# GpSimd makes the low part of q in the context/output stage

**Profiler page.** One profiled execution on the slowest core, in us unless ns is written; L12 is line 12 of the kernel. 1 busy time (PEld: TensorE's weight loads), 2 busy tenths in 40 slices (PEclk: granted clock), 3 DMA queues, 4 the chain that ended last, 5 costly groups with the idle time before them and its releaser, 6 DMA issues.

```text
span 2625.8 us, 39174 instructions
## 1 busy us (share of the span) xinstructions
PE 2518.7 (96%) x13516; PEld 2132.5 (81%) x13516; DVE 1365.5 (52%) x2886; ACT 658.5 (25%) x1108; POOL 438.4 (17%) x338
## 2 busy tenths in 40 slices
PE   6999989999999899699999999999999999999998
PEld 5999978879999788588788788788788788787886
DVE  5666679976666699843342442432432432432432
ACT  2222223322122233222321322312312322322222
POOL 0000002210000022212222222122221222212222
PEclk9999989999999899899999999999999999999999
DMA  4101112221110322232332333332431422412423
GB/s 154 64 32 64 48 30 92 96 89 48 48 64 32 98 96 93 91 97 38 76 81 45 86 69 61 80 62 53 102 57 36 110 53 40 123 33 46 117 38 43
DMA packets 95873, 182.75 MB, mean 70 GB/s; under 512 B 20768, under 2 KB 20768, under 8 KB 95776
## 3 DMA queue, kind: packets, MB, share of 16 engines
q0 software_dynamic: 28992, 68.71, 14.9%
q1 hardware_dynamic: 66784, 112.57, 13.1%
HBM read 112.83 MB, written 68.42 MB: 69 GB/s over the span
## 4 chain that ended last, share of the span: by engine, by line
PE 83%; DVE 9%; issue 4%; DMA 1%; DVEq 1%; SPq 1%; ACT 0%; POOL 0%; ACTq 0%; POOLq 0%
PE ps L948 26%; PE ps L950 26%; PE ps L949 26%; PE ps L1126 2%; DVE work L805 2%; DVE thr L731 1%; DVE xo L832 1%; PE ps L964 1%; DVE k_lo L821 1%; DVE mark L721 1%; DMA xq<-in_L_attn_x_dram 1%; DVE cand L717 1%; DVE rden L811 1%; PE ps L1116 1%; DVE rden L809 0%
## 5 line engine op out<-in xcount | busy, mean ns | idle before, releaser
L950 PE MATMUL ps<-xi_hi,w_lo 128*128 128x512 f32 x1024 | 402.0, 393 | 16.8 <-issue 16.8
L948 PE MATMUL ps<-w_hi,h_hi 128*128 128x512 f32 x1024 | 410.6, 401 | 0.0
L948 PE MATMUL ps<-xi_hi,w_hi 128*128 128x512 f32 x1024 | 403.9, 394 | 1.7 <-DVE xi_lo L894 1.6
L949 PE MATMUL ps<-xi_lo,w_hi 128*128 128x512 f32 x1024 | 402.3, 393 | 0.0
L950 PE MATMUL ps<-w_hi,h_lo 128*128 128x512 f32 x1024 | 401.0, 392 | 0.0
L949 PE MATMUL ps<-w_lo,h_hi 128*128 128x512 f32 x1024 | 400.0, 391 | 0.0
L424 POOL DMA_INDIRECT out_dram<-y,idx x128 | 213.0, 1664 | 1062.0 <-ACT y L548 1023.3
L920 DVE CAST h_hi<-hf 128x512 fp32r<-128x512 f32 x256 | 110.0, 430 | 457.2 <-ACT hf L531 457.2
L531 ACT ACTIVATE hf<-ps 128x512 f32<-128x512 f32 x256 | 153.1, 598 | 525.1 <-PE ps L950 525.1
L894 DVE TENSOR_TENSOR xi_lo<-ps,xi_hi 128x512 fp32r<-128x512 f32 x132 | 90.9, 689 | 304.8 <-ACT xi_hi L517 304.8
L948 PE MATMUL ps<-wq_hi,xT_hi 128*128 128x256 f32 (+2 forms) x768 | 248.0, 323 | 0.5 <-ACT qT L469 0.5
(11 more groups left out here) (150 smaller groups left out, 4230.6 us busy)
## 6 DMA issues: line engine op xcount, KB each, us to landing
w_raw<-in_L_ffn_w_dram SPq DMA_DIRECT2D x18, 2048.0 KB, 9.9
normed_rows<-xn SPq DMA_DIRECT2D x34, 512.0 KB, 3.0
xq<-in_L_attn_x_dram SPq DMA_DIRECT2D x33, 512.0 KB, 3.9
xo<-in_L_attn_x_dram SPq DMA_DIRECT2D x64, 256.0 KB, 2.7
out_dram<-xo SPq DMA_DIRECT2D x64, 256.0 KB, 2.0
qT<-in_L_attn_W_qkv_dram SPq DMA_DIRECT2D x3, 1024.0 KB, 7.6
out_dram<-y,idx POOLq DMA_INDIRECT x128, 4.9
rows<-normed_rows,idx POOLq DMA_INDIRECT x96, 3.8
```

What stands on the lines that cost most here:

```text
L948: nc.tensor.matmul(dst, a_hi, b_hi, start=start, stop=False, skip_group_check=True)
L949: nc.tensor.matmul(dst, a_hi, b_lo, start=False, stop=False, skip_group_check=True)
L950: return nc.tensor.matmul(dst, a_lo, b_hi, start=False, stop=stop, skip_group_check=True)
```

**Old kernel.**

| | us |
|---|---|
| time, median of 3 runs (lowest, highest) | 2623.97 (2622.67, 2626.57) |
| span of the profiled execution | 2625.8 |
| busy in the span: TensorE (PE) / VectorE (DVE) / ScalarE (ACT) / GpSimd (POOL) | 2518.7 / 1365.5 / 658.5 / 438.4 |
| 400 to 525 us of it, in the first context/output stage (125 us): PE / DVE / ACT / POOL busy | 119.11 / 116.32 / 37.94 / 28.52 |
| `xo` loads (64, SyncE queue), median from issue to landing | 2.7 |
| stores of `xo` (64, SyncE queue), median from issue to landing | 2.0 |

**Computes.**

```python
xn = _layernorm(x, axis=-1)                      # x: (2, 4096, 512)
x = x + _L0_attn_ref(xn, ...) + _L0_ffn_ref(xn, ...)

def _L0_attn_ref(x, W_qkv, b_qkv, W_out, b_out): # 16 heads of 32
    q, k, v = jnp.split(x @ W_qkv + b_qkv, 3, axis=-1)
    ...
    q_prime, k_prime = relu(q), relu(k)          # cos_w, sin_w: weights by position
    kv_cos = jnp.einsum('bhld,bhle->bhde', k_prime * cos_w, v)
    kv_sin = jnp.einsum('bhld,bhle->bhde', k_prime * sin_w, v)
    context = q_cos @ kv_cos + q_sin @ kv_sin    # per head
    norm = q_cos . k_cos_sum + q_sin . k_sin_sum
    output = context / (norm[..., None] + EPS)
    return output @ W_out + b_out

def _L0_ffn_ref(x, choice_w, w1, w2):            # 8 experts, each picks its 1024 tokens of a batch
    probs = softmax(x . choice_w)
    G, I = top_k(probs per expert, k)
    x_mlp = silu(x[I] @ w1) @ w2
    return zeros.at[b_idx, I].add(G[..., None] * x_mlp)
```

**Change tried.** GpSimd computes `q_lo`, which VectorE did. VectorE made the low part of tile t+1 in its step t, ahead of the context of tile t. GpSimd has it in the same loop as the bias add on the residual rows: the low part of tile t+1, then the bias add of tile t.

```diff
@@ gpsimd
             with pool.Fori(0, B) as b:
-                with pool.Fori(0, NT // 2) as j:
+                def q_lo(t, par):
+                    pool.wait_ge(q_hi_ready, b * NT + t + 1)
+                    nc.gpsimd.tensor_tensor(q_part(vv_lo, par), qT[:, :, bass.ds(t * P, P)],
+                                            q_part(vv_hi, par).bitcast(F32), ALU.subtract).then_inc(q_ready, 1)
+
+                def res(j, par):
+                    pool.wait_ge(xo_in[par], (b * (NT // 2) + j + 1) * 16)
+                    nc.gpsimd.tensor_tensor(xo[:, par, :], xo[:, par, :], bo[:, :], ALU.add).then_inc(res_ready, 1)
+
+                q_lo(0, 0)
+                with pool.Fori(0, NT // 2 - 1) as j:
                     for par in range(2):
-                        n = b * NT + j * 2 + par
-                        pool.wait_ge(xo_in[par], (b * (NT // 2) + j + 1) * 16)
-                        nc.gpsimd.tensor_tensor(xo[:, par, :], xo[:, par, :], bo[:, :], ALU.add).then_inc(res_ready, 1)
+                        q_lo(j * 2 + (par + 1), 1 - par)
+                        res(j, par)
+                q_lo(NT - 1, 1)
+                for par in range(2):
+                    res(NT // 2 - 1, par)
@@ vector
-                def q_lo(t, par):
-                    dve.wait_ge(q_hi_ready, b * NT + t + 1)
-                    nc.vector.tensor_tensor(q_part(vv_lo, par), qT[:, :, bass.ds(t * P, P)],
-                                            q_part(vv_hi, par).bitcast(F32), ALU.subtract).then_inc(q_ready, 1)
-
-                q_lo(0, 0)
                 softmax_end()
@@ vector, step(t, par)
-                    if not isinstance(t, int) or t < NT - 1:
-                        q_lo(t + 1, 1 - par)
                     if not isinstance(t, int) or t < NT:
                         o = work[:, 1, :, :]
```

**After the run.** Change in run time: +5.0%.

The changed kernel takes 2754.56 us (2753.68 to 2754.97, four runs) against 2625.27 us for the kernel before, measured beside it: 1.0495 times as long, with a 95% interval of 1.048 to 1.051. The forecast was 2700 us, with a range of 2670 to 2728 us. The span of the profiled execution went from 2625.8 to 2753.0 us.

What follows compares the result with a forecast made beforehand. VectorE was taken to bound the context/output stage at 11.13 us per two tiles. The change would close a cycle of some 13.85 us, 2.72 us more, over 28 pairs 76 us: forecast 2700 us, range 2670 to 2728 us.

Steps and rivals of the forecast that it cites:

- VectorE sets the pace before the change: Context/output stage: VectorE takes 11.13 us per two tiles; the 0.69 us per tile taken from it vanishes in its wait.
- A cycle closes over two tiles: Context/output stage, through GpSimd's order: 5.78 + 1.27 + 1.27 + 5.48 = 13.80 us, some 13.85 with handoffs, against 11.13.
- From the product to the next final add 5.48 us: Cycle's last stretch: context product's start to end of the last output matmul behind it, then the final add; 5.48 us.
- 28 pairs times the excess: Cycle binds from about tile 4, for 14 pairs of tiles in each of two batches: 28 x 2.72 = 76 us.
- The contention between GpSimd and VectorE as a lesser cost: VectorE's copy of `thr` took 1.29 us during GpSimd's add; doubled GpSimd work may make more of that, but VectorE has slack.
- The way to the other side: Store and load return early, TensorE sets the pace, its 0.53 us wait goes from 32 pairs: 17 us less; faster 0.05.

**Why the prediction was wrong, and where it was right.**

The main cause of the measured 129 us is GpSimd's order. The low part of q for tile t+1 stands behind the residual add of tile t-1, which waits for the final add of tile t-3, its store and the load into the same buffer; so TensorE's product for t+1 waits for a trip to memory and back, 28 times, 101.5 us in the trace. With nothing changed but that order (the low part made two tiles ahead, so behind the residual add of t-2) the kernel took 2640 us instead of 2755 us, beside 2624 us for the kernel before.

- **VectorE sets the pace before the change, and its gain is lost.** Right. VectorE has up to 4.9 us of idle time before a write of `work` in the changed kernel, so 0.69 us less work there are worth nothing.
- **A cycle closes over two tiles: final add, store, load, residual add, low part, product, final add.** Right, and in the trace link by link. One round took 5.53 us to the residual add (5.78 forecast), 1.22 us for it (1.27) and 1.26 us for the low part (1.27, an estimate from the residual add, of the same size). What the store or the load alone adds to that was not measured.
- **From the product to the next final add 5.48 us.** This is the step that failed. It was read from a stretch in which TensorE hardly stopped. In the changed kernel it took 7.1 us on average (6.7 to 7.9 us over 28 rounds), and the pair of tiles 15.37 us in the first batch instead of the 13.85 that were forecast. Two things lie in it. TensorE stands idle for 3.2 to 4.1 us before each such product and starts again at the lower of its two clock levels (1.2 and 2.4 GHz): matmuls of 264 columns start 0.22 us apart instead of 0.13, and the mean granted clock of the stage is 0.83 instead of 1.00. And the way through ScalarE and VectorE, which the sum left out, is hardly shorter, since VectorE is held up beside GpSimd: with TensorE's wait filled with matmuls that nobody needs, so that the clock was 0.96, the stretch still took 6.28 us in one round and the pair 14.77 us. So in the first batch 0.60 us of the 1.52 us missed are shown to be the clock's, net; in the second, where the pair went from 15.49 to 14.47 us, 1.01 us of 1.64. Of the other 0.92 us of the first batch, about half is one short instruction of VectorE on that way (it makes `rden`, the denominators), which took 0.64 us on average in the thirteen rounds with TensorE's wait filled, up to 1.07 us, where it takes 0.17 us alone; this share was not isolated by a run of its own, and what remains stays open.
- **28 pairs times the excess.** Right in the count. 28 x (15.37 - 11.1) = 120 us. The first final add of the stage comes 3.0 us later in the first batch (389.04 against 386.08 us) and 1.7 us later after the last one of the first batch in the second (364.1 against 362.4 us), and the expert stage is 2.2 us longer: together 127 us, and the spans differ by 127.2 us. The later start was not in the sum. GpSimd's first low parts now run beside VectorE's first steps: its split of the sums took 2.20 us instead of 1.26, and its first two divisions of the context 1.43 and 1.73 us instead of 0.69.
- **The contention between GpSimd and VectorE as a lesser cost, which slack would hide.** Half right. It is lesser: with one more GpSimd addition per tile on the kernel before, and VectorE's work as it was, the time rose by 33 us, and two short instructions of VectorE rose from 0.86 to 1.37 us per tile. But slack does not hide all of it, since some of it falls on the way from the product to the final add (the 0.64 us for 0.17 above).
- **The way to the other side: 2607 us if GpSimd stayed ahead.** Wrong by the same omission. With GpSimd two tiles ahead the kernel took 2640 us, 16 us more than before, not 17 us less: VectorE's two short instructions took 0.77 us more per tile, and 0.69 us were saved. That is some 5 us over the 60 tiles with a search step. By the last final add this kernel is 12.6 us behind the kernel before, and 5.9 us of these had come ahead of the first final adds of the two batches.

What holds VectorE up can be read from which instructions grow. With GpSimd two tiles ahead, the instruction that sets the next bit of the threshold search, with two operands in SBUF, took 0.16 us alone and 1.10 us beside GpSimd, and ended when GpSimd's instruction did; the final adds, which are of GpSimd's size but read one operand from PSUM, never took more than 0.69 us in the whole run, though most of them ran beside a GpSimd instruction. The Trainium skill, page "SBUF — State Buffer", section "Who interferes with whom", says that a VectorE instruction with two SBUF inputs contends with a GpSimd instruction that reads SBUF, and that the one that is issued second is blocked for the whole of the other. The trace agrees with it, in the 1.10 us for 0.16. Two operands are not the only case here, though: the instruction that makes `rden` reads a single tile in SBUF, took 0.17 to 0.18 us each of the 64 times in the kernel before, and up to 1.17 us in the changed kernel, ending with GpSimd's instruction.

**What to carry to other kernels.**

Before a step is moved to an engine with time to spare, look at what it will stand behind in that engine's order: an engine that is idle because it waits for a load is not free, and whatever is queued behind that wait gets its latency: here an instruction of 1.3 us stood behind 5.5 us from final add to residual add, and TensorE waited 3.6 us in each pair of tiles. Put the moved step ahead of the wait, by as many tiles as the buffers allow (two here took 115 of the 129 us away), and then price what the busier engine does to its neighbour: here 0.77 us of hold-ups for 0.69 us saved. When a sum puts a new wait on TensorE, don't price the work behind the wait with durations from a stretch in which TensorE never stopped.

**What was not expected of the hardware.**

With twenty-four matmuls added to a loop of the context/output stage, the expert stage was 24.5 us shorter than in the changed kernel (1515.4 against 1539.9 us), though its work is the same. Seven waits of TensorE that no other engine ended, one in each turn of the expert loop but one, 16.6 us in all in the changed kernel (16.8 us, up to 2.7 us each, in the kernel before), were gone, and the instruction queue moved 75 packets instead of 82, seven fewer. Loading of instructions at the turn of the expert loop would explain both numbers, if the longer program put the loop where nothing has to be loaded; no run here tested it. The Trainium skill, page "Runtime: NRT & Kernel Launch", section "Instruction fetch mechanics", states that a taken branch to a target outside the two loaded pages stops the engine until the page is fetched; the seven waits and seven packets fit that. So a time difference between two kernels is to be split by stage before it is given to a cause.
